# A third score buffer in the attention stage, with the denominator broadcast moved into the value accumulators

**Profile.** One profiled execution on the slowest core, in us unless ns is written; L12 is line 12 of the kernel. 1 busy time (PEld: TensorE's weight loads), 2 busy tenths in 40 slices (PEclk: granted clock), 3 DMA queues, 4 the chain that ended last, 5 costly groups with the idle time before them and its releaser, 6 DMA issues.

```text
span 14229.3 us, 121319 instructions; the slowest of 8 cores (14183.8 to 14229.3 us)
## 1 busy us (share of the span) xinstructions
PE 11671.8 (82%) x43808; PEld 4308.2 (30%) x43808; DVE 2346.2 (16%) x5256; ACT 4119.6 (29%) x4988; POOL 194.3 (1%) x361
## 2 busy tenths in 40 slices
PE   3235998399579939979979979899799799799897
PEld 1124111011011101124434434344344344344343
DVE  0345000000000000011121121221211211211212
ACT  1232554155245515531121122221211222212212
POOL 0000000000000000000000000000000000000000
PEclk7675555555555555569989989999899899899898
DMA  8522001700530080014334434333333334343333
GB/s 114 97 75 76 5 22 20 104 10 17 70 55 22 6 112 4 22 68 154 145 136 148 149 133 152 138 147 146 139 142 150 134 148 157 126 155 145 136 145 118
DMA packets 245769, 1438.91 MB, mean 101 GB/s; under 512 B 26605, under 2 KB 67830, under 8 KB 109126
## 3 DMA queue, kind: packets, MB, share of 16 engines
q1 hardware_dynamic: 178646, 1176.04, 22.5%
q0 software_dynamic: 40944, 204.77, 10.4%
q10 hardware_dynamic: 25600, 50.34, 0.9%
HBM read 1517.84 MB, written 201.59 MB: 121 GB/s over the span
## 4 chain that ended last, share of the span: by engine, by line
PE 77%; another core or an unknown queue 9%; DVE 7%; ACT 4%; issue 2%; DMA 1%; DVEq 0%; ACTq 0%; POOL 0%; POOLq 0%; SPq 0%
PE pO L807 25%; PE pH L787 25%; PE pAv L546 13%; PE pSc L561 12%; DVE aXnT L326 1%; ACT bEx L597 1%; PE pQL L418 1%; PE pQL L426 1%; DVE aSm L296 1%; DVE aVar L304 1%; DVE bAssy L637 1%; DMA bD<-bncr 0%; DVE aXnT L330 0%; ACT cHR L840 0%
## 5 line engine op out<-in xcount | busy, mean ns | idle before, releaser
L787 PE MATMUL pH<-cXnT,cW 128*128 128x512 bf16 x16384 | 3575.1, 381 | 223.0 <-ACT cHR L840 223.0
L807 PE MATMUL pO<-cHW,cW 128*128 128x512 bf16 x16384 | 3556.3, 379 | 90.8 <-DVE cHW L930 90.8
L840 ACT ACTIVATE cHR<-pH,cB 128x512 bf16<-128x512 f32 x2048 | 1409.8, 689 | 5434.4 <-PE pH L787 5395.9
L597 ACT ACTIVATE bEx<-pSc 128x1024 bf16<-128x1024 f32 x2048 | 2084.8, 1025 | 2709.6 <-PE pSc L561 2708.6
L561 PE MATMUL pSc<-bQ,KT 64*128 64x512 bf16 x4096 | 2007.8, 596 | 873.3 <-DVE bAssy L637 762.1
L787 PEld LDWEIGHTS pH<-cXnT,cW 128*128 128x128 bf16 x16384 | 1603.8, 98 | 2179.0 <-issue 277.8
L807 PEld LDWEIGHTS pO<-cHW,cW 128*128 128x128 bf16 x16384 | 1594.0, 98 | 2036.3 <-issue 131.4
L546 PE MATMUL pAv<-bEx,bVE 128*65 128x512 bf16 x4096 | 2100.8, 628 | 0.0
L930 DVE TENSOR_TENSOR cHW<-cHR,cWbc 128x512 bf16<-128x512 bf16 x2048 | 871.8, 426 | 2685.3 <-ACT cHR L840 2685.3
L561 PEld LDWEIGHTS pSc<-bQ,KT 64*128 64x128 bf16 x4096 | 273.3, 105 | 2430.6 <-issue 2411.7
L546 PEld LDWEIGHTS pAv<-bEx,bVE 128*65 128x65 bf16 x4096 | 419.5, 147 | 1624.3 <-issue 1622.3
(11 more groups left out here) (94 smaller groups left out, 2181.6 us busy)
## 6 DMA issues: line engine op xcount, KB each, us to landing
cW<-w1b SPq DMA_DIRECT2D x512, 1024.0 KB, 6.3
cW<-w2b SPq DMA_DIRECT2D x512, 1024.0 KB, 6.2
w1b<-w1t POOLq DMA_DIRECT2D x8, 8192.0 KB, 126.6
w2b<-w2t POOLq DMA_DIRECT2D x8, 8192.0 KB, 163.0
aX<-x SPq DMA_DIRECT2D x16, 2048.0 KB, 7.6
aX<-xo SPq DMA_DIRECT2D x8, 2048.0 KB, 7.7
bXr<-xo SPq DMA_DIRECT2D x8, 2048.0 KB, 14.3
bnc<-bAssy POOLq DMA_DIRECT2D x128, 128.0 KB, 2.3
```

Source lines behind the costliest of these rows:

```text
L597: inst = s.activation(bEx[:, (gu % 4) * 1024:(gu % 4 + 1) * 1024], pSc[u % 2][:], AF.Exp, scale=0.125)
L787: inst = t.matmul(pH[fc % 3][:], cW1[ug % 3][:, ((fc % 4) * 8 + dc) * 128: ((fc % 4) * 8 + dc + 1) * 128], xnb[:, dc * 512:(dc + 1) * 512] ...
L807: inst = t.matmul(pO[dc % 2][:], cW2[vg % 3][:, fc * 128:(fc + 1) * 128], cHW[:, fc * 512:(fc + 1) * 512], start=(first and fc == 0), stop ...
L840: inst = s.activation(cHR[:, (fc % 3) * 512:(fc % 3 + 1) * 512], pH[fc % 3][:], AF.Relu, bias=cB1[:, e * 32 + fc:e * 32 + fc + 1])
```

**Starting point.**

| | before |
|---|---|
| time, median of 3 | 14317.78 us (14288.89 to 15209.28) |
| time of the profiled execution | 14230.82 us |
| its span on the slowest core | 14229.3 us (cores 14183.8 to 14229.3) |
| TensorE matmul busy | 11671.8 us, 82% |
| attention, score matmuls L561 x4096 | 2007.8 us busy |
| attention, value matmuls L546 x4096 | 2100.8 us busy |
| attention, exponential L597 x2048 | 2084.8 us busy, 1025 ns each |
| reciprocal L640 x8 | 6558 ns each |
| granted TensorE clock, 1500 to 6000 us | 0.53 |
| granted TensorE clock, 6400 us to the end | 0.96 |

**Task.**

```python
xn = _layernorm(x, axis=-1)                        # x: (4, 8192, 1024)
q = relu(xn @ Wq_w.T + Wq_b)                       # 16 heads of 64
k = relu(keys @ Wk_w.T + Wk_b)                     # keys, values: (1, 4096, 1024)
v = relu(values @ Wv_w.T + Wv_b)
score = einsum('bhsd,bhtd->bhst', qh, kh) / sqrt(64)
attn = softmax(score, axis=-1)
a = einsum('bhst,bhtd->bhsd', attn, vh)
s = transpose(a, (0, 1, 3, 2)).reshape(q.shape) + xn
g = silu(ffn(xn))                                  # 8 dense experts of width 4096, top-2 weights, LayerNorm
x = x + s * g
```

**Modification.** There are three pSc, and the value matmuls run three units behind the scores. pDb is gone: the denominators of a head are spread in two halves of 512 into the pAv that the next head doesn't use, the first half after the next head's unit 2, the second after its unit 6, and the reciprocal is taken in two halves. Each score matmul bumps the semaphore b_sc, where the second of a unit did before. For the first tile of a head the first score also waits for the reciprocals of the head before last.

```diff
--- before.py
+++ after.py
@@ -454,9 +454,8 @@
             bDiv = stb.enter_context(nc.sbuf_tensor("bDiv", [128, 1024], F32))
             bXr = stb.enter_context(nc.sbuf_tensor("bXr", [128, 4 * 1024], F32))
             bScr = stb.enter_context(nc.sbuf_tensor("bScr", [128, 4 * 1024], F32))
-            pSc = [stb.enter_context(nc.psum_tensor(f"pSc{i}", [128, 1024], F32)) for i in range(2)]
+            pSc = [stb.enter_context(nc.psum_tensor(f"pSc{i}", [128, 1024], F32)) for i in range(3)]
             pAv = [stb.enter_context(nc.psum_tensor(f"pAv{i}", [128, 512], F32)) for i in range(2)]
-            pDb = stb.enter_context(nc.psum_tensor("pDb", [128, 1024], F32))
 
             @blk.gpsimd
             def _(g):
@@ -496,7 +495,7 @@
                         c_qT[0].bump(sync.dma_start(out=bQ[0][:], in_=d_qts[0]), 16)
                     if hp < 3:
                         if hp >= 1:
-                            sync.wait_ge(b_sc.h, gu_of(hp - 1, 1, NQT - 1, NU - 1) + 1)
+                            sync.wait_ge(b_sc.h, 2 * (gu_of(hp - 1, 1, NQT - 1, NU - 1) + 1))
                         c_qT[(hp + 1) % 2].bump(sync.dma_start(out=bQ[(hp + 1) % 2][:],
                                                                in_=d_qts[hp + 1]), 16)
                     for a in range(2):
@@ -509,7 +508,7 @@
                         ), 16)
                         sync.wait_ge(c_bn.h, bn_head_done(hp, a))
                         if h >= 1:
-                            sync.wait_ge(b_dn.h, h)
+                            sync.wait_ge(b_dn.h, 2 * h)
                         c_d8.bump(sync.dma_start(out=bD8[:],
                                        in_=d_bncr2[a].rearrange("(j c) -> j c", j=8)
                                        ), 16)
@@ -526,12 +525,14 @@
             @blk.tensor
             def _(t):
                 pending_tail = []
-                def emit_tail(h):
-                    t.wait_ge(c_d8.h, 16 * (h + 1))
-                    if h >= 1:
-                        t.wait_ge(b_rc.h, h)
-                    t.matmul(pDb[:, 0:512], cRep8[:], bD8[:, 0:512], start=True, stop=True)
-                    inst = t.matmul(pDb[:, 512:1024], cRep8[:], bD8[:, 512:1024],
+                def emit_tail_half(h, half):
+                    if half == 0:
+                        t.wait_ge(c_d8.h, 16 * (h + 1))
+                        t.wait_ge(b_ae.h, 16 * (h + 1))
+                    else:
+                        t.wait_ge(b_rc.h, 2 * h + 1)
+                    inst = t.matmul(pAv[h % 2][:], cRep8[:],
+                                    bD8[:, half * 512:(half + 1) * 512],
                                     start=True, stop=True)
                     b_dn.bump(inst, 1)
                 for hp in range(4):
@@ -552,28 +553,34 @@
                                 b_av.bump(inst, 1)
                             for u in range(NU):
                                 gu = gu_of(hp, a, qt, u)
-                                if gu >= 2:
-                                    t.wait_ge(b_ex.h, gu - 1)
-                                if u == 0 and (hp * 2 + a >= 1 or qt >= 1):
-                                    t.wait_ge(b_ae.h, ev_idx(hp, a, qt) - 1)
+                                if gu >= 3:
+                                    t.wait_ge(b_ex.h, gu - 2)
+                                if u == 0:
+                                    h = 2 * hp + a
+                                    if h >= 1 or qt >= 1:
+                                        t.wait_ge(b_ae.h, ev_idx(hp, a, qt) - 1)
+                                    if qt == 0 and h >= 2:
+                                        t.wait_ge(b_rc.h, 2 * (h - 1))
                                 for tcl in range(2):
                                     tc = u * 2 + tcl
-                                    inst = t.matmul(
-                                        pSc[u % 2][:, tcl * 512:(tcl + 1) * 512],
+                                    b_sc.bump(t.matmul(
+                                        pSc[u % 3][:, tcl * 512:(tcl + 1) * 512],
                                         KT[64 * a:64 * a + 64,
                                            hp * TKV + tc * 128: hp * TKV + (tc + 1) * 128],
                                         bQ[hp % 2][64 * a:64 * a + 64, qt * 512:(qt + 1) * 512],
-                                        start=True, stop=True)
-                                b_sc.bump(inst, 1)
+                                        start=True, stop=True), 1)
                                 if qt == 0 and u == 2 and pending_tail:
-                                    emit_tail(pending_tail.pop())
-                                if u >= 2:
-                                    emit_av(u - 2, last=False)
-                            for um in (NU - 2, NU - 1):
+                                    emit_tail_half(pending_tail[-1], 0)
+                                if qt == 0 and u == 6 and pending_tail:
+                                    emit_tail_half(pending_tail.pop(), 1)
+                                if u >= 3:
+                                    emit_av(u - 3, last=False)
+                            for um in (NU - 3, NU - 2, NU - 1):
                                 t.wait_ge(b_ex.h, gu_of(hp, a, qt, um) + 1)
                                 emit_av(um, last=(um == NU - 1))
                         pending_tail.append(2 * hp + a)
-                emit_tail(pending_tail.pop())
+                emit_tail_half(pending_tail[-1], 0)
+                emit_tail_half(pending_tail.pop(), 1)
 
             @blk.scalar
             def _(s):
@@ -591,11 +598,11 @@
                                 emit_store(pending_store.pop())
                             for u in range(NU):
                                 gu = gu_of(hp, a, qt, u)
-                                s.wait_ge(b_sc.h, gu + 1)
+                                s.wait_ge(b_sc.h, 2 * (gu + 1))
                                 if gu >= 4:
                                     s.wait_ge(b_av.h, gu - 3)
                                 inst = s.activation(bEx[:, (gu % 4) * 1024:(gu % 4 + 1) * 1024],
-                                                    pSc[u % 2][:], AF.Exp, scale=0.125)
+                                                    pSc[u % 3][:], AF.Exp, scale=0.125)
                                 b_ex.bump(inst, 1)
                         h = 2 * hp + a
                         s.wait_ge(c_xr.h, 16 * (h + 1))
@@ -636,10 +643,11 @@
                                 v.wait_ge(c_bn.h, 32 * (ev_idx(hp, a, qt) - 2))
                             b_ae.bump(v.tensor_copy(bAssy[0:65, sl * 512:(sl + 1) * 512],
                                                     pAv[a][0:65, :]), 1)
-                        v.wait_ge(b_dn.h, h + 1)
-                        inst = v.reciprocal(bDiv[:], pDb[:])
-                        b_rc.bump(inst, 1)
-                        v.wait_ge(b_rc.h, h + 1)
+                        v.wait_ge(b_dn.h, 2 * h + 1)
+                        b_rc.bump(v.reciprocal(bDiv[:, 0:512], pAv[h % 2][:]), 1)
+                        v.wait_ge(b_dn.h, 2 * h + 2)
+                        b_rc.bump(v.reciprocal(bDiv[:, 512:1024], pAv[h % 2][:]), 1)
+                        v.wait_ge(b_rc.h, 2 * (h + 1))
                         v.wait_ge(c_scr.h, 16 * (h + 1))
                         for i in range(4):
                             vf.bump(v.tensor_tensor(bScr[:, i * 1024:(i + 1) * 1024],
@@ -655,9 +663,9 @@
                         ve_fill(hp + 2)
         B_SP = c_sp.n
         assert B_SP == A_SP + 16 * 8
-        assert b_sc.n == 2048 and b_av.n == 2048 and b_ex.n == 2048
+        assert b_sc.n == 4096 and b_av.n == 2048 and b_ex.n == 2048
         assert b_ae.n == 128
-        assert b_sg.n == 32 and b_dn.n == 8 and b_rc.n == 8 and b_ve.n == 8
+        assert b_sg.n == 32 and b_dn.n == 16 and b_rc.n == 16 and b_ve.n == 8
         assert c_bn.n == 4096
 
         st_ab.close()
```

**Estimate beforehand.** The prediction took TensorE at half clock to set attention's pace, with gains only at tile edges: 114 tiles x 0.71 us = 81 us off 14317.8, other stages untouched, giving 14237 us, range 14150 to 14310.

**Effect.** Faster: a run takes 2.1% less time than it did.

The changed kernel took 14088.4 us in the median of 9 runs (13942.3 to 15127.7); the kernel before took 14820.6 us in the median of its 10 (14237.8 to 15609.4). In many executions of either kernel one die ran longer than the other at a lower granted clock, and all ratios, times and counts of tiles from here on leave such executions and cores out. By them the ratio is 0.979, 95% interval 0.973 to 0.985. So about 300 us are gone, where 81 were forecast.

What follows compares the result with a forecast made beforehand.

Steps and rivals of the forecast that it cites:

- What bounds the stage: Attention, middle of a tile: TensorE at half clock never waits, 1.96 us per unit; a third score buffer gives nothing there.
- What the edge gives: Attention tile's edge: covered exponential wait about 0.45 us plus one alternation less, about 0.24 us; 81 us over 114 tiles.
- the first term: Tile's edge: the third score pair goes out at once, covering about 0.45 us of the wait for the first exponential.
- That the clock would stay: Attention stage: TensorE sets the pace at half clock, and the saving was summed at that clock, 81 us.
- a rise: TensorE's clock rising in attention would be the way to more than 2% faster; that outcome got chance 0.04.
- Which part does it: Attention: the bump after every score should be free, and the split reciprocal on VectorE, later by a few us, costs nothing.
- What holds the clock down: Tile's edge: TensorE's wait of 1.01 us for the copy of pAv stays under the change.

**Why the prediction missed its range.**

- **What bounds the stage.** Said: TensorE at half clock, and a third buffer can give nothing inside a tile, only at its edge. The tile did not change inside: a unit of four matmuls took 1.96 us before and takes 1.96 after wherever the clock is at half. Right.
- **What the edge gives.** Said: 0.71 us a tile, of which 0.45 for the wait for the first exponential, now covered, and 0.24 for one alternation of scores and values less; 81 us over 114 tiles. Measured between tiles that ran at half clock throughout: 32.48 us became 31.61, 0.87 us, 102 us over 117 tiles. The mechanism was right and the first term a little small: before, a tile's third pair of scores started 2.33 us after its first (4425.05 less 4422.72), where four matmuls in a row take 1.71, so that going on without a wait is worth 0.62 us and not 0.45. This would not have taken the time out of the range.
- **That the clock would stay.** This is the step that failed. The sum took TensorE's clock in attention as fixed at half; a rise was named as the way to more than 2% but not priced, and given 4%. The rise is the main cause of the measured gain: with the change 8 to 17 tiles of a core ran through at 2.4 GHz in 18.4 us, where none of 128 had before; full clock went from 276-291 us of attention to 526-672. On the slowest core that is 143 of the 245 us that ordinary tiles lost, against 102 for the order of the work. The rows for it were there: before the change the first four scores of some tiles already ran in 1.02 us and of others in 1.86, so the clock was rising and falling at the edges, and an edit to the edge could move it.
- **Which part does it.** The split of the denominator work and the semaphore bump on each score were expected to be free, and were: with both kept but two score buffers and the value matmuls two units behind, attention took 4788 to 4811 us, as before, without one tile at full clock. With the third buffer and the value matmuls still two units behind it gave 6 to 23 tiles at full clock and 13992.9 us beside 14230.5. With the buffer and the lag of three units, but the wait for the first exponential put back, it was 15 to 18 tiles and a ratio of 0.980. So with three buffers either the end of that wait or the longer lag is enough; without both, no tile ran through at full clock.
- **What holds the clock down.** The wait for the copy of pAv, 1.01 us at each tile's edge, which the prediction rightly called unchanged and wrongly took for worth only its length. When the tiles alternate between the two pAv it is gone, and the kernel took 12678.3 us beside 14254.6 and 14276.7: 1.01 us a tile was 130 us of waiting, and 1400 us of attention came back.
- **What the clock follows.** The Trainium skill, "TensorE: Matmul & The Clock Gate", section "What's actually happening", says that the throttled clock is the default and that activity releases it. The traces agree: with the idle time at the edge in place attention had a granted clock of 0.53 (before) and 0.56 (after) from 1500 to 2350 us, and without it the clock was 1.00 over 14 tiles of the first head.
- **What stays open.** Which amount of work, and in which order around the edge, lets the clock rise and hold. Moving one pair of value matmuls from behind a tile's last scores to ahead of them left the 1.01 us of the copy in place and gave 32 to 40 whole tiles at full clock on four cores, and 13755.0 us beside 14230.5. It had been expected to lose some of the gain or to change nothing. And the 10 long intervals, at heads' starts and behind the weight casts, lost 56 us on the slowest core, 44 of them in one interval, for a reason that no run took apart.

**What to carry to other kernels.**

Where TensorE's matmuls of one form show two durations in a trace (here 1.03 and 0.60 us for a pair), price each periodic wait on TensorE twice: for its length, and for the clock that it may lose until the next edge. Here a wait of 1 us in a loop of 31 us was worth 3% of the stage by its length, and some 28% more (1270 of 4496 us) by the clock. A prediction for an edit at such an edge needs a term for the clock, with a wide range.

**What the runs showed of the hardware that was not expected.**

- Past the first units of a tile, alternating pairs of scores and values kept whichever level they had to its end: 1.96 us a unit at half clock with no idle time in the rows, 1.085 us at full clock, with none either. With the copy's wait gone TensorE still sets the pace there, though barely: in each tile of 17.4 us ScalarE runs its 16 exponentials in 15.96 us and then waits 1.42 us for scores, as its timeline on core 5 shows. In the traced execution of the changed kernel no tile lay between 20 and 28 us.

```profile
1595.49 15.96 ACT L604 ACTIVATE bEx<-pSc 128x1024 bf16<-128x1024 f32 x16 [1.42 <-PE pSc L560]
```

- 0.46 us of idleness for an exponential did not drop the full clock: with the copy's wait gone the clock stayed up over that wait, edge after edge. With 1.01 us for the copy ahead of it, it fell at most edges and held at some: in the changed kernel the clock held over the edge at 5112.96 us and fell behind the one at 5131.40, and both have eight value matmuls in 1.98 us, 1.01 us idle, six scores in 1.45 us and 0.46 us idle.

```profile
5112.96 1.45 PE L566 MATMUL pSc<-bQ,KT 64*128 64x512 bf16 x6 [1.01 <-DVE bAssy L644]
5114.87 0.59 PE L566 MATMUL pSc<-bQ,KT 64*128 64x512 bf16 x2 [0.46 <-ACT bEx L604]
```
